# Context load moved from SyncE's DMA queue to ScalarE's, behind the table load

## The chip, the cores and the metric

One Trainium2 chip, all 8 NeuronCores. The same program runs on every core on its own slice of the tokens; the cores don't talk to each other. The metric is the device time of the slowest core in microseconds (us), lower is better. Times of single instructions are from one profiled execution.

## The reference

What is computed, for x of (2, 2048, 512), a context of (2, 128, 512) and a key mask of (2, 1, 128), all in float32:

```python
h = layernorm(x)
Q, K, V = h @ W_Q, ctx @ W_K, ctx @ W_V          # 512 x 512 weights, split into 16 heads of 32
scores = einsum("bhqd,bhkd->bhqk", Q, K) / sqrt(32);  scores[masked keys] = -inf
x = x + (softmax(scores) @ V) @ W_O
h = layernorm(x)
x = x + mx_quantize(h) @ mx_quantize(W_F).T + bias   # FP6 E2M3 grid, one scale for 32 values
```

## The kernel before

Each core takes 512 tokens as four tiles of 128 rows (x1, index i) and the 128 context rows of its batch entry. Everything is written by hand: five engine programs, each in the order in which its calls stand at the end of its block, joined by semaphores. An engine that waits holds everything behind it in its own order.

SyncE (lines 304 to 344) issues all loads of tokens, context and weights at the start, without a wait between them, in this order: token tile 0, tile 1, the context (line 308), tile 2, W_K part 0, W_Q part 0, tile 3, W_K parts 1 and 2, W_Q part 1, W_K part 3, W_Q parts 2 and 3, then the feed-forward weight, W_V, W_O and the bias. A part is 256 KB, 128 rows of 2 KB; the last three weights are 1 MB each. A transfer runs on up to 16 DMA engines. ScalarE issues one DMA, the 128 bytes of the key mask (load_mask, line 516), and then loads its activation table by an exponential of one column (load_table, line 521), which waits for a constant that GpSimd writes (mhalf, line 363). Its next work is the copy of the transposed tile 0 (xT_high(0), line 513), which waits for TensorE.

The chain at the start of the kernel is: token tile i lands; VectorE takes its statistics (x_stats, line 746; x_moments, line 750; x_variance, line 754), GpSimd raises the variance to the power -1/2 (token_rstd, line 381), VectorE normalises (x_norm, line 759), TensorE transposes (xT, line 1019), ScalarE and VectorE split the result into a high and a low part (lines 513 and 690). VectorE's order in this stretch is

```python
x_stats(0); valid_diagonal(); first_valid(); x_moments(0); pick_matrix(); x_variance(0)
x_stats(1); same_heads(); x_norm(0); remainder_rows(); x_moments(1); x_variance(1); x_norm(1)
x_stats(2); x_moments(2); x_variance(2); mask_column()
```

so the statistics of tile 1 stand ahead of the normalisation of tile 0. TensorE runs seven warm-up products (line 1024), then xT(0), the product that transposes the context and replaces its masked rows (context, line 1050, waits for the context's landing and for pick), xT(1), and then keys(0), the first quarter of the product with W_K (line 1065), which waits for ctxT (copied by ScalarE, line 513), for mask_bias (VectorE's mask_column, line 710) and for the landing of W_K part 0. The rest of TensorE's order (the other key and query products, scores, the weighted values, the projection with W_O, the feed-forward product) follows behind keys(0).

The context buffer ctx_sb is written by this one load, and long after the context product VectorE uses it again for the reciprocals of the softmax sums.

Of the kernel before, what the change touches and what calls it, by code (L numbers as in the profile page):

```python
# [32 lines left out]
def attention_ffn(nc, x, ctx, mask, w_q, w_k, w_v, w_o, w_f, bias, out):  # L33
# [26 lines left out]
    def by_k(w):  # L60
        return w.rearrange("(k p) n -> p k n", p=P)

    def col(c):
        return slice(c * P, (c + 1) * P)

    with ExitStack() as es:
        def sb(name, shape, dt=F32):
            return es.enter_context(nc.sbuf_tensor(name, shape, dt))

        def sem(name):  # L70
            return es.enter_context(nc.semaphore(name))
# [32 lines left out]
        ctx_sb = sb("ctx_sb", [P, D])  # L104
# [62 lines left out]
        def by_chunk(b):  # L167
            return b.rearrange("p (c t) -> p c t", c=KC)
# [25 lines left out]
        ctx_in = sem("ctx_in")  # L194
# [107 lines left out]
        @block.sync  # L302
        def _(sp):
            def load_tokens(i):
                sp.dma_start(x1[:, i, :], x_tile[i]).then_inc(x_in[i], 16)  # L305

            def load_context():
                sp.dma_start(ctx_sb[:], ctx).then_inc(ctx_in, 16)

            def load_keys(k):  # L310
                sp.dma_start(wk_raw[:, k, :], by_k(w_k)[:, k, :]).then_inc(wk_in[k], 16)

            def load_queries(c):
                sp.dma_start(wq_raw[:, c, :], q_chunk[c]).then_inc(wq_in[c], 16)

            def load_ffn():
                sp.dma_start(wf_raw[:], by_k(w_f)).then_inc(wf_in, 16)

            def load_values():
                sp.dma_start(wv_raw[:], by_k(w_v)).then_inc(wv_in, 16)  # L320

            def load_projection():
                sp.dma_start(wo_raw[:], by_k(w_o)).then_inc(wo_in, 16)

            def load_bias():
                sp.dma_start(bias_rows[:], bias.rearrange("(o n) -> o n", o=1).to_broadcast([P, D])).then_inc(
                    bias_in, 16)

            load_tokens(0)
            load_tokens(1)  # L330
            load_context()
            load_tokens(2)
            load_keys(0)
            load_queries(0)
            load_tokens(3)
            load_keys(1)
            load_keys(2)
            load_queries(1)
            load_keys(3)
            load_queries(2)  # L340
            load_queries(3)
            load_ffn()
            load_values()
            load_projection()
            load_bias()

            for n, (i, columns, _) in enumerate(out_parts):
                sp.wait_ge(o_ready, n + 1)
                sp.dma_start(out_tile[i][:, columns], x1[:, i, columns]).then_inc(stored, 16)
            sp.wait_ge(stored, 16 * len(out_parts))  # L350
# [160 lines left out]
        def _(act):  # L511
            def copy(dst, src, ready, scale=1.0):
                nc.scalar.activation(dst, src, ACT.Copy, scale=scale).then_inc(ready, 1)  # L513

            def load_mask():
                nc.scalar.dma_start(m_u8[:], mask).then_inc(mask_in, 16)

            def load_table():
                act.wait_ge(mhalf_ready, 1)

                nc.scalar.activation(warm[:], mhalf[:], ACT.Exp).then_inc(table_loaded, 1)
# [6 lines left out]
            def context_turned():  # L528
                act.wait_ge(ctxT_full, 1)
                copy(ctxT[:], by_chunk(bank_ctx), ctxT_ready)  # L530
# [6 lines left out]
            def xT_high(i):  # L537
                act.wait_ge(xT_full, i + 1)
                copy(xnT[0][:, :, col(i)], by_chunk(bank_xT[i]), xnT_hi)
# [77 lines left out]

            load_mask()
            load_table()
            xT_high(0)  # L620
            context_turned()
            xT_high(1)
# [761 lines left out]
```

## Time and profile before

| | us |
|---|---|
| median of 3 runs | 79.65 (79.48 to 79.70) |
| profiled execution, its own time | 79.61 |
| its span, slowest core (core 6) | 77.9 |
| spans of the eight cores | 76.9 to 77.9 |
| TensorE busy | 73.1 (94%) |
| VectorE, GpSimd, ScalarE busy | 54.0, 44.2, 42.5 |
| DMA, main queue | 4320 packets, 7.87 MB, 34.0% of 16 engines' span |

The span runs from the first to the last instruction of a core; the time of the execution holds what lies around it as well. Busy shares are of the span. The DMA engines work from about 1.7 to 27 us on the loads and again at the end on the stores.

### The profile page before, as it was taken

Reading aid. Unit: us, or ns where it says so; the run is one execution under the profiler, and the core shown is the slowest. Engines: PE = TensorE matmul, PEld = TensorE weight load, DVE = VectorE, ACT = ScalarE, POOL = GpSimd, SP = SyncE. Lnnn points to the kernel's source line nnn. Section 1 sums busy time; section 2 is a strip of 40 time slices with the busy share of each in tenths; the row PEclk is TensorE's granted clock in tenths of the full one; section 3 lists DMA queues with packets and bytes.
Section 4 is the critical chain, followed back from the end, with each engine's and each line's share of the span. In section 5 each row is a group of like instructions: output and inputs, shape, how many; then the busy total and the mean of one; then the engine's idle time right before and its main releaser. Section 6 shows DMA issues by size and latency. Waiting matters only on the chain.

```text
span 77.9 us, 1736 instructions; the slowest of 8 cores (76.9 to 77.9 us)
## 1 busy us (share of the span) xinstructions
PE 73.1 (94%) x659; PEld 53.5 (69%) x659; DVE 54.0 (69%) x126; ACT 42.5 (55%) x72; POOL 44.2 (57%) x67
## 2 busy tenths in 40 slices
PE   2999969999999999999999999999999999999960
PEld 0646959999888775536655645687788868778950
DVE  2396885543899988995755769994588897430960
ACT  3400477484110587648979797261978988552000
POOL 6423019569803994198815174007878997889500
PEclk9999999999999999999999999999999999999998
DMA  0999799999999200000000000000000000300244
GB/s 17 240 176 296 84 386 394 368 301 338 280 258 320 57 0 0 0 0 0 8 0 8 0 0 8 0 0 4 0 4 0 0 8 0 134 1 0 95 168 141
DMA packets 4330, 7.97 MB, mean 102 GB/s; under 512 B 354, under 2 KB 610, under 8 KB 4322
## 3 DMA queue, kind: packets, MB, share of 16 engines
q1 hardware_dynamic: 4320, 7.87, 34.0%
q8 instruction: 5, 0.08, 0.4%
q14 instruction: 3, 0.02, 0.1%
q10 hardware_dynamic: 2, 0.00, 0.0%
HBM read 6.82 MB, written 1.05 MB: 101 GB/s over the span
## 4 chain that ended last, share of the span: by engine, by line
PE 83%; DMA 10%; SPq 2%; DVE 1%; issue 1%
PE scores L1203 15%; PE scores L1093 11%; DMA wk_raw<-in_L_xattn_W_K 10%; PE scores L1234 7%; PE bank L1234 7%; PE bank L1108 5%; PE bank L1019 5%; PE bank L1065 5%; PE scores L1136 5%; PE bank L1152 5%; PE bank L1122 4%; PE bank L1165 4%; PE bank L1079 4%; SPq L305 2%; PE scores L1165 1%; PE scores L1139 1%
## 5 line engine op out<-in xcount | busy, mean ns | idle before, releaser
L779 DVE TENSOR_REDUCE row_max<-bank 128x4 f32<-128x512 f32 x16 | 10.5, 683 | 1.3 <-PE bank L1108 1.2
L406 POOL TENSOR_TENSOR ratio<-wf_raw,rscl 128x512 f32<-128x512 f32 x4 | 4.2, 1050 | 12.1 <-DVE rscl L804 12.1
L554 ACT ACTIVATE grid<-ratio 128x512 fp8e4<-128x512 f32 x8 | 5.0, 629 | 6.2 <-POOL ratio L406 6.2
L381 POOL TENSOR_TENSOR rstd<-veps,mhalf 128x1 f32<-128x1 f32 x8 | 4.4, 554 | 5.5 <-DVE veps L754 5.5
L391 POOL TENSOR_TENSOR wq_lo<-wq_raw,wq_hi 128x512 fp32r<-128x512 f32 x4 | 5.2, 1294 | 3.4 <-ACT wq_hi L513 3.4
L1108 PE MATMUL bank<-k_diag,q 128*128 128x512 f32 x16 | 7.0, 465 | 0.0
L1203 PE MATMUL scores<-wo_hi,xnT_hi 128*128 128x512 f32 x16 | 6.6, 411 | 0.0
L1203 PE MATMUL scores<-wo_hi,xnT_lo 128*128 128x512 f32 x16 | 6.4, 397 | 0.0
L1203 PE MATMUL scores<-wo_lo,xnT_hi 128*128 128x512 f32 x16 | 6.3, 395 | 0.0
L424 POOL TENSOR_TENSOR wo_lo<-wo_raw,wo_hi 128x512 fp32r<-128x512 f32 x4 | 5.1, 1279 | 2.0 <-ACT wo_hi L513 2.0
L513 ACT ACTIVATE xnT_hi<-scores 128x512 fp32r<-128x512 f32 x4 | 2.4, 596 | 6.6 <-PE scores L1019 6.6
L1024 PE MATMUL bank<-warm_tile 128*128 128x512 bf16 x9 | 4.2, 626 | 1.5 <-DVE warm_tile L693 1.5
L577 ACT ACTIVATE wq_raw<-scores,mask_bias 128x1024 f32<-128x1024 f32 x4 | 4.2, 1111 | 1.1 <-PE scores L1139 1.1
L411 POOL TENSOR_TENSOR wv_raw<-grid,dscl 128x512 f32<-128x512 fp8e4 x4 | 4.2, 1050 | 1.1 <-ACT grid L554 1.1
L1093 PE MATMUL scores<-xnT_hi,wq_lo 128*128 128x512 f32 x12 | 4.7, 396 | 0.0
L1093 PE MATMUL scores<-xnT_lo,wq_hi 128*128 128x512 f32 x12 | 4.7, 395 | 0.0
L1093 PE MATMUL scores<-xnT_hi,wq_hi 128*128 128x512 f32 x12 | 4.7, 395 | 0.0
L1065 PE MATMUL bank<-ctxT,wk_raw 128*128 128x128 f32 x32 | 4.1, 277 | 0.6 <-DMA wk_raw<-in_L_xattn_W_K 0.6
L406 POOL TENSOR_TENSOR ratio<-wq_raw,rscl 128x512 f32<-128x512 f32 x4 | 4.2, 1049 | 0.8 <-DVE rscl L816 0.8
L577 ACT ACTIVATE wv_raw<-scores,mask_bias 128x1024 f32<-128x1024 f32 x4 | 4.2, 1111 | 0.5 <-PE scores L1139 0.5
L1234 PE MATMUL bank<-wf_hi,k_diag 128*128 128x512 f32 x16 | 4.4, 407 | 0.0
L1065 PEld LDWEIGHTS bank<-ctxT,wk_raw 128*128 128x128 f32 x32 | 3.8, 191 | 0.8 <-ACT ctxT L513 0.8
(144 smaller groups left out, 193.8 us busy)
## 6 DMA issues: line engine op xcount, KB each, us to landing
x<-in_x SPq DMA_DIRECT2D x4, 256.0 KB, 4.9
wk_raw<-in_L_xattn_W_K SPq DMA_DIRECT2D x4, 256.0 KB, 8.5
wq_raw<-in_L_xattn_W_Q SPq DMA_DIRECT2D x4, 256.0 KB, 8.6
wf_raw<-in_L_ffn_weight SPq DMA_DIRECT2D x1, 1024.0 KB, 11.4
wv_raw<-in_L_xattn_W_V SPq DMA_DIRECT2D x1, 1024.0 KB, 14.6
wo_raw<-in_L_xattn_W_O SPq DMA_DIRECT2D x1, 1024.0 KB, 16.2
out_x<-x SPq DMA_DIRECT2D x3, 256.0 KB, 2.0
ctx_sb<-in_ctx SPq DMA_DIRECT2D x1, 256.0 KB, 5.3
```

The lines of the kernel that those rows point to most:

```text
L381: nc.gpsimd.tensor_tensor(rstd[at], veps[at], mhalf[:], ALU.pow).then_inc(rstd_ready, 1)
L391: nc.gpsimd.tensor_tensor(wq[1][:, c, :], wq_raw[:, c, :], wq[0][:, c, :].bitcast(F32), ALU.subtract).then_inc(wq_lo[c], 1)
L406: nc.gpsimd.tensor_tensor(blocks(ratio[:, m % 2, :]), blocks(src), per_block(rscl[:, m, :]), ALU.mult).then_inc(ratio_ready, 1)
L424: nc.gpsimd.tensor_tensor(wo[1][:, c, :], wo_raw[:, c, :], wo[0][:, c, :].bitcast(F32), ALU.subtract).then_inc(wo_lo[c], 1)
L554: nc.scalar.activation(grid[:, m % 2, :], ratio[:, m % 2, :], ACT.Copy, bias=-TIE, saturate=False).then_inc(grid_ready, 1)
L577: nc.scalar.activation(probs_by_chunk[c % 2][:, 2 * two:2 * two + 2, :], bank_st[two][:], ACT.Exp, bias=mask_bias[:], scale=SCALE).then_in ...
L779: nc.vector.tensor_reduce(row_max[:, i, c // 2, c % 2:P:DH], bank_mx[n % 3].rearrange("p (h k) -> p h k", k=P), AX_X, ALU.max).then_inc(mx ...
L1065: last = nc.tensor.matmul(bank_kT[:, col(c)], wk_raw[:, k, col(c)], ctxT[:, k, :], start=k + c == 0, stop=k == KC - 1, skip_group_check=True)
L1093: last = nc.tensor.matmul(bank_q[c], wq[a][:, c, col(k)], xnT[b][:, k, :], start=k == 0 and n == 0, stop=k == KC - 1 and n == 2)
L1108: nc.tensor.matmul(bank_mx[n % 3], q2[:, 0, c, col(i)], k_diag[:, c, :, :].rearrange("p h k -> p (h k)"), start=True, stop=True).then_inc( ...
L1203: last = nc.tensor.matmul(bank_wo[i], attnT[a][:, k, col(i)], wo[b][:, k, :], start=k == 0 and n == 0, stop=k == KC - 1 and n == 2)
L1234: last = nc.tensor.matmul(ff[:, columns], xdT[a][i % 2][:, k, :], wf[b][:, k, columns], start=(a, b, k) == (0, 0, 0), stop=(a, k) == (1, K ...
```

## The change

The context's load is taken out of SyncE's list, where it stood third, and put into ScalarE's, behind the exponential that loads the table and ahead of the first copy. Its semaphore, its destination and the wait of the context product stay as they were.

```diff
@@ SyncE
-            def load_context():
-                sp.dma_start(ctx_sb[:], ctx).then_inc(ctx_in, 16)
...
             load_tokens(0)
             load_tokens(1)
-            load_context()
             load_tokens(2)
             load_keys(0)
@@ ScalarE
+            def load_context():
+                nc.scalar.dma_start(ctx_sb[:], ctx).then_inc(ctx_in, 16)
...
             load_mask()
             load_table()
+            load_context()
             xT_high(0)
             context_turned()
```

## Rows read from the trace of the kernel before

**Rows 1.** Spans of the cores, with the mean granted TensorE clock
```profile
core 1: 77.1 us, clock 1.000
core 3: 77.8 us, clock 1.000
```

**Rows 2.** The chain of waits of core 6: start us, length us, what
```profile
2.64 7.81 DMA wk_raw<-in_L_xattn_W_K
```

**Rows 3.** DMA issues of core 6, tiles 0 and 1, context, tile 2; us to landing
```profile
x<-in_x SPq DMA_DIRECT2D x1, 256.0 KB, 2.9
...
x<-in_x SPq DMA_DIRECT2D x1, 256.0 KB, 3.7
...
ctx_sb<-in_ctx SPq DMA_DIRECT2D x1, 256.0 KB, 5.3
...
x<-in_x SPq DMA_DIRECT2D x1, 256.0 KB, 6.2
```

**Rows 4.** Timeline of core 6, first DMA issues and ScalarE: start us, length us, instruction
```profile
0.79 0.51 ACTq L516 DMA_DIRECT2D m_u<-in_mask_Bx1xS_bk  x1
...
1.33 1.28 ACT L521 ACT_TABLE_LOAD   x1 [1.33 <-PEq L1376]
...
1.70 0.42 SPq L308 DMA_DIRECT2D ctx_sb<-in_ctx  x1
1.85 0.10 POOL L363 MEMSET mhalf<- 128x1 f32 x1
...
1.99 0.32 DVE L697 CAST m_row<-m_u 1x128 f32<-1x128 uint8 x1 [0.54 <-DMA m_u<-in_mask_Bx1xS_bk]
...
2.63 0.20 ACT L521 ACTIVATE warm<-mhalf 128x1 f32<-128x1 f32 x1
...
8.11 0.60 ACT L513 ACTIVATE xnT_hi<-scores 128x512 fp32r<-128x512 f32 x1 [5.28 <-PE scores L1019]
```

**Rows 5.** Timeline of core 6, VectorE and TensorE up to keys(0)
```profile
4.07 3.15 PE L1024 MATMUL bank<-warm_tile 128*128 128x512 bf16 x7
...
5.08 0.68 DVE L746 BATCH_NORM_STATS2 stats<-x 128x6 f32<-128x512 f32 x1
...
6.59 0.23 PEld L1019 LDWEIGHTS scores<-ident,xn 128*128 128x128 f32 x1 [0.28 <-DVE xn L759]
...
7.01 1.06 PE L1019 MATMUL scores<-ident,xn 128*128 128x128 f32 x4
...
7.87 1.65 PE L1050 MATMUL bank<-pick,ctx_sb 128*128 128x128 f32 x8
...
8.38 0.69 DVE L746 BATCH_NORM_STATS2 stats<-x 128x6 f32<-128x512 f32 x1 [0.30 <-DMA x<-in_x]
...
10.59 1.13 PE L1065 MATMUL bank<-ctxT,wk_raw 128*128 128x128 f32 x8 [0.64 <-DMA wk_raw<-in_L_xattn_W_K]
```

**Rows 6.** The same stretch of the timeline on core 3
```profile
5.15 0.69 DVE L746 BATCH_NORM_STATS2 stats<-x 128x6 f32<-128x512 f32 x1 [0.30 <-DMA x<-in_x]
...
7.86 1.91 PE L1050 MATMUL bank<-pick,ctx_sb 128*128 128x128 f32 x8
...
10.46 1.16 PE L1065 MATMUL bank<-ctxT,wk_raw 128*128 128x128 f32 x8 [0.25 <-ACT ctxT L513]
```

**Rows 7.** The same stretch of the timeline on core 1
```profile
6.98 0.60 PE L1019 MATMUL scores<-ident,xn 128*128 128x128 f32 x4
...
7.42 1.06 PE L1050 MATMUL bank<-pick,ctx_sb 128*128 128x128 f32 x8
...
8.02 0.69 DVE L746 BATCH_NORM_STATS2 stats<-x 128x6 f32<-128x512 f32 x1
...
9.28 1.13 PE L1065 MATMUL bank<-ctxT,wk_raw 128*128 128x128 f32 x8 [0.36 <-DVE mask_bias L710]
```

**Rows 8.** The chain of waits of core 5
```profile
9.40 18.05 DMA wo_raw<-in_L_xattn_W_O
```

**Rows 9.** Core 3 by stretches: us, PE, PEld, DVE, ACT, POOL busy, PEclk, DMA share, GB/s
```profile
4.00:5.00 1.00, 1.00 (x4) 0.45 (x5) 0.85 (x6) 0.00 (x0) 0.00 (x0) 1.00 0.26 102
```

## The prediction

> **What bounds the kernel now.** I read the spans of the cores first (core 6 is the slowest, with the page's 77.9 us; two others in [rows 1]), then the chain of waits of the slowest one [rows 2], then the landings of the first transfers [rows 3], and then the timeline of the first 11 us on a slow, a second slow and a quick core [rows 4 to 7]. The reader is to see three things. First, the chain ends in TensorE work that follows on without a pause from keys(0), the first product with W_K, at 10.59 us; so what the change can move is the moment at which keys(0) starts. Second, cores differ in that moment: 10.59 on core 6 (span 77.9), 10.46 on core 3 (77.8), 9.28 on core 1 (77.1). A keys(0) that is 1.2 to 1.3 us earlier goes with a span that is 0.7 to 0.8 shorter, so about 0.6 of a shift between cores is seen at the end, and the other part goes into later waits: on core 5 the chain of waits runs through the load of W_O, which lands at 9.40 + 18.05 = 27.45 [rows 8]. Third, keys(0) has three feeders that end close together: ctxT, mask_bias and the first part of W_K. On core 6 it is the W_K part (landed at 2.64 + 7.81 = 10.45), on core 3 ctxT, on core 1 mask_bias [rows 2, 6, 7].
>
> **What stands ahead of ctxT and mask_bias.** The DMA engines are what is scarce: a transfer of 256 KB that SyncE issues at 1.23 us (token tile 1) takes 3.7 us to land, the context 5.3, tile 2 6.2 and the first part of W_K 7.8 [rows 2, 3]. They land at 4.9, 7.0, 8.4 and 10.45. On VectorE x_stats(1) stands in program order *ahead* of x_norm(0). It starts at 5.08, 0.15 after tile 1 has landed on core 6; on core 3 it starts at 5.15 and has waited 0.30 for that landing [rows 5, 6]. So tile 1 has no slack on the two slowest cores. TensorE has a little: the weights for the transposes of tile 0 are loaded from 6.59 (0.23 long, so it could start at 6.82) and it starts at 7.01, held by the seven warm-up products [rows 5]. The context product follows at 7.87, with the context landed at 7.0: a slack of 0.65 before its first weight load at 7.65, which is 0.22 ahead of the product.
>
> **The change part by part.**
>
> Removed from SyncE: one issue of 0.42 us at 1.70 [rows 4]. Tile 2, the four parts each of W_K and W_Q, tile 3, the rest of the weights and the bias are each issued one place, some 0.45, earlier. I value that at nothing: from issue to landing they take 6 to 8 us, against 0.42 for issuing one, so they wait for DMA engines and not for SyncE. Bounds: 0 to -0.45 us for their landing. The bytes ahead of the first part of W_K are the same (tiles 0, 1, 2 and the context), so its 10.45 stays.
>
> Added to ScalarE: one issue. The only one of that queue, the mask's, took 0.51; ScalarE's next work after the table load and the warm-up exponential is at 8.11, after 5.28 us of idleness [rows 4]. That hides the issue completely; uncovered it would be 0.5 us. No wait is added, and nothing is queued behind it but that copy at 8.11.
>
> When does it issue? The lower bound is the start of the exponential's wait being over: mhalf is written at 1.85 + 0.10 = 1.95. The upper one is the end of the exponential, 2.63 + 0.20 = 2.83 [rows 4]. The row on the table load leans to the lower end: it started at 1.33, before mhalf was written, so the exponential's wait doesn't hold ScalarE's sequencer at the line's begin, and a DMA needs only the sequencer. I take 2.0. The mask's byte row needed 0.79 to 1.99 = 1.20 from issue to being used [rows 4], so the first context rows are at the DMA engines by 3.2 at the latest, and by 4.0 for the late issue.
>
> The Trainium skill's page "Perfetto Trace Analysis", section "Per-engine timelines", lets a sequencer go on to decode once it has pushed an instruction into the wait queue. By that rule alone the issue would come at about 1.4, before the wait is over; the context would then meet tile 0 as well, and the sum below would be some 0.2 larger.
>
> What does it meet there? Before, the order on SyncE's queue was tile 0, tile 1, context. At 3.2 on core 6 tile 0 has not fully landed (0.79 + 2.9 = 3.7 is its landing [rows 3]), so tile 1 is nearly all outstanding. Each of the 16 engines holds 8 rows of tile 1 and 8 of the context (128 rows each), now in two queues. If it takes them in turn, the last row of tile 1 goes one row ahead of the last of the context instead of eight ahead. Two bounds follow for tile 1's landing on core 6: 4.9, as now, and 7.0, where the context lands now. I take 6.7 (7.0 less one or two rows of eight in a stretch of 2.1 us), because taking turns puts it at the far end; the context itself stays at 7.0.
>
> The sum, on core 6 (core 3 beside it; its context lands 0.1 later):
> - x_stats(1): 6.7 + 0.05 = 6.75 instead of 5.08, +1.67 (core 3: about 6.85 for 5.15, +1.70).
> - x_norm(0) is moved as much: the weight load is at 6.59 + 1.67 = 8.26, the first transpose at 8.49 for 7.01, +1.48 [rows 5]. TensorE idles from 7.2 to 8.5.
> - The context product: four transposes to it take 0.85 on the slow cores (7.01 to 7.86) and 0.44 on core 1 (6.98 to 7.42); the product is 1.91 on core 3 and 1.06 on core 1 [rows 6, 7]. These are TensorE's two clock levels, 1.2 and 2.4 GHz. The copy of ctxT and the hand-over are 0.69 (core 3: 9.77 to 10.46). So keys(0) could start at 8.49 + 0.44 + 1.06 + 0.69 = 10.68 at the high level and at 8.49 + 0.85 + 1.91 + 0.69 = 11.94 at the low one. Before, the level rose somewhere in 9.2 to 9.8 on the slow cores; in between I get about 11.2.
> - mask_bias: x_stats(2) to keys(0) is 8.02 to 9.28 = 1.26 on core 1 [rows 7]. Without the tile-2 wait of 0.30, x_stats(2) was due at 8.08 on core 6 [rows 5], now at 9.75, so keys(0) is not before 11.0.
> - keys(0): 11.2 for 10.59 and 10.46, +0.6 to +0.8. The W_K part (10.45) no longer holds it. The quick cores are moved by more (core 1 to about 10.9 to 11.0), and end beside the slow ones.
>
> At the end of the program: between 0.6 of it, as between the cores, and all of it, since nothing after keys(0) on core 6 waits for long. I take all of +0.7. The profiled execution took 79.61 around a span of 77.9, and the median of the runs is 79.65; so 79.61 + 0.7 = 80.3. Own range of this case: 79.9 (0.35 at the high level, 0.43 on core 3) to 81.1 (+1.5, the low level throughout).
>
> **The rivals.**
>
> *Served in whole shares: no change.* If an engine finishes its eight rows of tile 1 before it turns to the other queue, tile 1 lands as now, the context behind it as now, and every row up to keys(0) stays: 79.6. For it: the landings come in the order of issue. Against it: an engine that is still on tile 0 at 3.2 would put the context ahead of tile 1, and that is the late engine, which sets the landing.
> The Trainium skill's "DMA: Bandwidth & Descriptors", section on queues, rings and completion order, has an engine go round its queues and change only at packet boundaries, a packet being typically 9 to 17 descriptors. With eight rows to a transfer and engine, that is this rival; no row of the kernel before shows two queues at work together.
>
> *Late issue: the context itself is late.* Issued at 2.83, its rows come at 4.0, when most of tile 1 is through, and share with tile 2. Tile 1 moves by 0.1 to 0.3, the context goes from 7.0 to near tile 2's 8.4. The product starts at about 8.4 instead of 7.87, +0.5; on core 3 that is +0.4 at keys(0), on core 6 the W_K wait takes most. About 79.9.
>
> *Clock: slower still.* TensorE now works without a gap from 4.07 to past the context product on the slow cores, and then the level rises. A gap of 1.3 us at 7.2 may postpone the rise. Two us more at the low level cost 1.0 (the product's 1.91 against 1.06 is the ratio). It decides once tile 1 is late by more than 1 us: 81.3.
>
> *Two queues move more: faster.* From 4 to 5 us the DMA engines of core 3 were busy at 0.26 and moved 102 GB/s, a hole in the stream [rows 9]. If that is a hole in SyncE's queue alone, the context goes through in it, and all that follows lands 0.3 to 0.5 earlier; the 0.64 us for which core 6 waited for W_K [rows 5] shrink, core 3's ctxT sets the end with 77.8, and x_stats(1) is no later. About 79.3. Against it: engines that are slow by memory would stall both queues.
>
> **How the numbers follow.** Tile 1 late 0.42 (80.3), whole shares 0.23 (79.6), two queues faster 0.19 (79.3), context late 0.12 (79.9), clock 0.04 (81.3). A measurement of this kernel tells from no change what is over 0.3%, 0.24 us: faster 0.19, same 0.23 (with what each neighbour spills over the line cancelling), slower 0.58. The range, 79.25 to 81.2, takes in the first four cases but for their tails; the likeliest one's own is 79.9 to 81.1.
>
> **What would show it.** ScalarE's issue at about 2.0, not 2.8. Tile 1 landing at 6 to 7 us and x_stats(1) waiting for it 1 us or more; the transposes of tile 0 at 8.2 to 8.7; keys(0) fed by mask_bias or ctxT at 11.0 to 11.5 on all cores. If tile 1 lands at 4.9 and x_stats(1) stays at 5.1, the step on turns is wrong and with it the forecast; if the context lands at 8 or later, the late issue is right; if W_K's first part lands well ahead of 10.4 on all cores, the two queues move more. What would upset everything is a tile 1 that is on time with a time that is slower all the same.

## The result and the profile after

The changed kernel takes 81.4 us (median of 10 runs, 81.24 to 81.79) against 79.7 for the kernel before in the same session (10 runs, nine of them 79.48 to 80.09 and one 81.44); the ratio is 1.0218, with a 95% interval of 1.0192 to 1.0244. It is slower by 1.7 us, where +0.7 was forecast, and it lies above the range's end of 81.2. Ratios here leave out disturbed executions, those more than 1.5% above the fastest of the same kernel or with one half of the cores slowed; on the one chip on which e5_late, e10_early_before and e11_early_after ran all were disturbed (the kernel before took 82.81 there), so those three are read by stretches of their profiles and against that chip's runs alone.

Spans and mean granted clock of the changed kernel's cores (the kernel before: [rows 1]):

```profile
core 0: 77.8 us, clock 1.000
core 1: 77.1 us, clock 1.000
core 2: 78.2 us, clock 1.000
core 3: 78.3 us, clock 1.000
core 4: 78.1 us, clock 1.000
core 5: 77.9 us, clock 1.000
core 6: 79.5 us, clock 1.000
core 7: 77.5 us, clock 1.000
```

One core stands apart: seven cores end by 78.3, some 0.4 later than before, and core 6 another 1.2 later. That isn't chance of this one execution. In all 11 executions of the changed kernel whose core spans are recorded, one to four cores lie at 79.1 to 80.1 and all others at 78.4 or below, with nothing between; the time of the program is that of the cores apart. They are 24 of 88 core spans. In 45 executions of the kernel before, recorded beside the experiments on three other chips, one core span of 360 is at 79.1 or above.

The timeline of core 6 shows where that core's time goes (start us, length us, instruction; answers [rows 4, 5]):

```profile
2.00 0.37 ACTq L515 DMA_DIRECT2D ctx_sb<-in_ctx  x1
...
5.08 0.68 DVE L746 BATCH_NORM_STATS2 stats<-x 128x6 f32<-128x512 f32 x1
...
7.01 1.06 PE L1019 MATMUL scores<-ident,xn 128*128 128x128 f32 x4
...
8.65 2.05 PE L1050 MATMUL bank<-pick,ctx_sb 128*128 128x128 f32 x8 [0.59 <-DMA ctx_sb<-in_ctx]
...
10.49 1.06 PE L1019 MATMUL scores<-ident,xn 128*128 128x128 f32 x4
...
11.39 1.91 PE L1065 MATMUL bank<-ctxT,wk_raw 128*128 128x128 f32 x8
```

And the same four groups of products on core 3, which is not apart (answers [rows 6]):

```profile
7.00 1.06 PE L1019 MATMUL scores<-ident,xn 128*128 128x128 f32 x4
...
9.01 1.13 PE L1050 MATMUL bank<-pick,ctx_sb 128*128 128x128 f32 x8 [0.94 <-DMA ctx_sb<-in_ctx]
...
9.97 0.60 PE L1019 MATMUL scores<-ident,xn 128*128 128x128 f32 x4
...
10.82 1.16 PE L1065 MATMUL bank<-ctxT,wk_raw 128*128 128x128 f32 x8 [0.25 <-ACT ctxT L509]
```

The reader is to see four things. The context is issued at 2.00, as forecast. x_stats(1) still starts at 5.08: tile 1 is not late. The context product waits, on core 6 until 8.65 for 7.87 before, on core 3 until 9.01 for 7.86. And on core 6 TensorE does that product, the transposes of tile 1 and keys(0) at half speed: 2.05 for 1.13, 1.06 for 0.60 and 1.91 for 1.16. That is the lower of its two levels, 1.2 GHz for 2.4, though the mean granted clock reads 1.000 for this core: on these rows the length of an instruction of known shape shows the level and that column doesn't. On core 3 the transposes of tile 0 ran at the low level too (1.06), but after a longer pause the product runs at the high one: there the level rose during the pause. On core 6 it rose only toward the end of keys(0), whose 1.91 us compare with 2.07 at the low level throughout (e6_gap, below); before the change it rose there during the context product (1.65, [rows 5]). keys(0) is through at 13.30 on core 6 and at 11.98 on core 3, a difference of 1.3, and the spans differ by 1.2.

The landings on core 6, us from issue (tile 1; then tile 2 and the context; before: [rows 3]):

```profile
x<-in_x SPq DMA_DIRECT2D x1, 256.0 KB, 3.7
...
x<-in_x SPq DMA_DIRECT2D x1, 256.0 KB, 5.4
ctx_sb<-in_ctx ACTq DMA_DIRECT2D x1, 256.0 KB, 6.5
```

Tile 1 takes the same 3.7 as before. Tile 2, issued at 1.70 now, lands at 7.1, about where the context was (7.0), and the context at 8.5, about where tile 2 was (8.4). On core 6 the two have changed places, and on all eight cores tile 2 now lands ahead of the context. The chain of waits says the same (start us, length us, what; before it ran through W_K's first part, [rows 2]):

```profile
2.00 6.52 DMA ctx_sb<-in_ctx
8.52 0.14 issue
8.65 2.05 PE bank L1050 x8
```

### The profile page after: what moved, and what is told of

It is laid out like the page before. It is cut to its first block, busy times and chain, and to the rows that moved or that the text cites. A ratio compares the mean times of both kernels' runs of the same rounds, so it can differ in the third digit from the quotient of the medians.

```text
span 79.5 us, 1736 instructions; the slowest of 8 cores (77.1 to 79.5 us)
## 1 busy us (share of the span) xinstructions
PE 74.8 (94%) x659; PEld 54.7 (69%) x659; DVE 53.8 (68%) x126; ACT 42.4 (53%) x72; POOL 44.2 (56%) x67
## 3 DMA queue, kind: packets, MB, share of 16 engines
HBM read 6.82 MB, written 1.05 MB: 99 GB/s over the span
## 4 chain that ended last, share of the span: by engine, by line
PE 86%; DMA 8%; ACT 1%; ACTq 1%; DVE 1%; issue 0%
PE scores L1203 14%; PE scores L1093 11%; DMA ctx_sb<-in_ctx 8%; PE scores L1234 7%; PE bank L1234 7%; PE bank L1065 6%; PE bank L1108 5%; PE bank L1019 5%; PE scores L1136 5%; PE bank L1152 4%; PE bank L1122 4%; PE bank L1165 4%; PE bank L1079 4%; PE bank L1050 3%; PE scores L1019 2%; PE scores L1165 1%
## 5 line engine op out<-in xcount | busy, mean ns | idle before, releaser
L779 DVE TENSOR_REDUCE row_max<-bank 128x4 f32<-128x512 f32 x16 | 10.5, 684 | 1.3 <-PE bank L1108 1.2
L402 POOL TENSOR_TENSOR ratio<-wf_raw,rscl 128x512 f32<-128x512 f32 x4 | 4.2, 1049 | 12.1 <-DVE rscl L804 12.1
L690 DVE TENSOR_TENSOR xnT_lo<-scores,xnT_hi 128x512 fp32r<-128x512 f32 x4 | 2.7, 687 | 3.7 <-ACT xnT_hi L509 3.7
L1065 PE MATMUL bank<-ctxT,wk_raw 128*128 128x128 f32 x32 | 4.9, 310 | 0.0
L1065 PEld LDWEIGHTS bank<-ctxT,wk_raw 128*128 128x128 f32 x32 | 4.6, 224 | 0.2 <-ACT ctxT L509 0.2
```

The source lines that it names most:

```text
L402: nc.gpsimd.tensor_tensor(blocks(ratio[:, m % 2, :]), blocks(src), per_block(rscl[:, m, :]), ALU.mult).then_inc(ratio_ready, 1)
L779: nc.vector.tensor_reduce(row_max[:, i, c // 2, c % 2:P:DH], bank_mx[n % 3].rearrange("p (h k) -> p h k", k=P), AX_X, ALU.max).then_inc(mx ...
L1065: last = nc.tensor.matmul(bank_kT[:, col(c)], wk_raw[:, k, col(c)], ctxT[:, k, :], start=k + c == 0, stop=k == KC - 1, skip_group_check=True)
```

## The experiments

**e1_order: the kernel before, with the context fourth on SyncE's queue.**

```diff
-            load_context()
             load_tokens(2)
+            load_context()
```

> The kernel before, with the context fourth instead of third on SyncE's queue (behind token tile 2); ScalarE issues only the mask. Theory A (place in the order): what costs is only that the context's rows go out behind tile 2; the context then lands at about 8.1 to 8.4 here too, the context product waits for it 0.3 to 1.0 us on nearly all cores, and the time is 81.2 to 81.5, as after the change. Rival B (two queues): the second queue itself costs, by taking turns with tile 2 and W_K; with one queue the context lands not later than tile 2 did before (7.7 to 8.4), keys(0) starts 0.3 us later at most on the slow cores, and the time is 79.7 to 80.2.

Measured: 79.95 us against 80.01, ratio 0.9986 (0.9953 to 1.002) over seven of ten executions: no difference. The context did land late, at 7.7 to 8.9 on the eight cores. On core 0, where the pause is the longest, it landed 6.7 us after an issue at about 2.2:

```profile
9.02 1.13 PE L1050 MATMUL bank<-pick,ctx_sb 128*128 128x128 f32 x8 [1.33 <-DMA ctx_sb<-in_ctx]
```

Each theory misses in part: A has the landing and not the time, B the time and not the landing. The context is late with one queue as well, so the second queue is not needed for that, and it costs nothing measurable as long as no core stands apart. The slowest core of this profile is at 78.2. But the three other executions took 81.3 to 81.5 with one core at 79.5 to 79.7 each. So the late context has at most a small price of its own, and with some chance a large one.

**e2_ahead: the changed kernel with the context's issue ahead of the table load.**

```diff
             load_mask()
-            load_table()
             load_context()
+            load_table()
```

> The changed kernel with the context's issue on ScalarE ahead of the table load instead of behind it: issued at 1.31 instead of 2.00, between SyncE's issues of tile 1 (1.23) and tile 2 (1.70). Theory A (the order of issue over both queues sets the order of service): the context lands as in the kernel before (5.7 to 7.4), no wait at the context product, 79.6 to 79.8. Rival B (engines take turns between the queues as soon as both have work): tile 1 lands at 6 to 7, x_stats(1) starts 1 us or more late, 80.3 or more. Rival C (anything in ScalarE's queue is late by some 0.7 us against SyncE's): the context lands 0.3 to 0.7 later than before, 79.9 to 80.5.

Measured: 81.69 us (four executions), ratio 1.019 (1.0135 to 1.0245). Here tile 1 is what is late, as in the forecast for the change itself. Landings on core 1 (us from issue at the end), tile 1 and the context:

```profile
x<-in_x SPq DMA_DIRECT2D x1, 256.0 KB, 6.2
ctx_sb<-in_ctx ACTq DMA_DIRECT2D x1, 256.0 KB, 6.3
```

And the same core's timeline:

```profile
7.43 0.69 DVE L746 BATCH_NORM_STATS2 stats<-x 128x6 f32<-128x512 f32 x1 [2.15 <-DMA x<-in_x]
...
8.76 1.11 PE L1019 MATMUL scores<-ident,xn 128*128 128x128 f32 x4 [1.47 <-DVE xn L759]
```

Tile 1 (issued at 1.23) and the context (1.30) land together at 7.4 to 7.6 on this core. Over the eight cores tile 1 lands at 5.0 to 7.5, and the context 0.2 to 0.4 behind it on each: two transfers whose issues overlap in time share the engines, and the first waits nearly as long as the second. Of the five cores where tile 1 landed at 7.1 or later, four have keys(0) at 11.2 to 11.6 with the products at the high level and end at 78.6 to 79.0; the fifth, core 1, does the context product in 1.92 and ends at 80.0. Rival B holds for this kernel.

**e5_late: the changed kernel with the context's issue held until the statistics of tile 0.**

```diff
+                act.wait_ge(f_stat, 1)
                 nc.scalar.dma_start(ctx_sb[:], ctx).then_inc(ctx_in, 16)
```

> The changed kernel with the context's issue held on ScalarE until the first statistics of tile 0 are done (about 4.5 us); by then SyncE has issued tiles 0 to 3, W_K parts 0 to 2 and W_Q part 0, and most of these rows are still queued. Theory A (engines take turns between the two queues once the rows are there): the context lands at 7.5 to 9, well ahead of W_Q part 0 and tile 3. Rival B (service in the order of issue over both queues, as a single line): the context lands behind W_K part 2, at 12 or later, keys(0) not before 14, and the time is 84 or more.

The timeline of core 6, with the issue and the wait at the product:

```profile
4.19 0.37 ACTq L516 DMA_DIRECT2D ctx_sb<-in_ctx  x1
...
12.01 2.04 PE L1051 MATMUL bank<-pick,ctx_sb 128*128 128x128 f32 x8 [3.94 <-DMA ctx_sb<-in_ctx]
```

Its DMA row on the same core, between those of the two SyncE loads issued just before it (W_K part 2, at 4.06) and just after it (W_Q part 1, at 4.54); the last figure is again us from issue:

```profile
wk_raw<-in_L_xattn_W_K SPq DMA_DIRECT2D x1, 256.0 KB, 8.0
ctx_sb<-in_ctx ACTq DMA_DIRECT2D x1, 256.0 KB, 7.7
wq_raw<-in_L_xattn_W_Q SPq DMA_DIRECT2D x1, 256.0 KB, 9.3
```

The context lands at 11.9, beside the W_K part issued 0.13 ahead of it (12.1), behind all that SyncE had issued earlier (the last of it at 11.0) and ahead of the W_Q part (13.8); on the other cores it lands at 12.3 to 12.8. 89.17 us (three executions) against 82.81 on that chip. After a pause of 3.9 to 4.7 us the context product took 2.04 or 2.05 on all eight cores. Theory A is refuted: an empty second queue gets no turn ahead of a long first one. Rival B holds: over both queues, service follows the order of issue, give or take the loads issued right beside it.

**e9_tile2_behind: the changed kernel with tile 2's issue held until the table is loaded.**

```diff
             load_tokens(1)
+            sp.wait_ge(table_loaded, 1)
             load_tokens(2)
```

> The changed kernel with SyncE's issue of tile 2, and all behind it, held until ScalarE's warm-up exponential is through (2.83), so that the context is issued between tile 1 and tile 2 again, though from ScalarE's queue. Theory A (the rows of a transfer reach the DMA engines in the order of issue over both queues, and what was issued close together shares): tile 1 lands at 4.1 to 5.2, the context at 5.7 to 7.4, no wait at the context product, 79.6 to 80.1, no difference from the kernel before. Rival B (the second queue itself is slow): the context lands at 8 or later and the time is 81 or more.

Measured: 79.99 us against 79.96, ratio 0.9988 (0.995 to 1.0027) over eight of ten executions: no difference from the kernel before. The two others took 81.30, with a core at 79.6, and 85.86, with one at 84.1; of 18 executions of the kernel before on that chip one took 82.19, with a core at 80.5. The context lands at 5.1 to 7.3 on the eight cores, and no context product waits for it. The context's row of core 6 reads 4.6 us to landing, so it is there at 6.6, from ScalarE's queue:

```profile
ctx_sb<-in_ctx ACTq DMA_DIRECT2D x1, 256.0 KB, 4.6
```

Theory A holds, B falls: the second queue is not slow by itself. Put between tiles 1 and 2 in time, it costs nothing.

**e4_wait and e6_gap: the kernel before, its transfers untouched, the context product made to wait.**

```diff
                 pe.wait_ge(ctx_in, 16)
+                pe.wait_ge(x_in[2], 16)      # e4_wait; in e6_gap: pe.wait_ge(wk_in[0], 16)
```

> The kernel before with one more wait: the context product also waits for tile 2's landing (7.7 to 8.4), no transfer is moved. Theory A (the late start of the context product is the whole cause, with its clock loss): 80.5 to 81.5, with one or more cores at a low level until keys(0) is through. Rival B (the shifted transfers of W_K, W_Q and tile 2 matter too): a smaller loss, 79.8 to 80.3, since these land as before.

> The kernel before, its transfers untouched, with one more wait at the context product: for the first part of W_K (lands at 8.2 to 10.5). TensorE pauses for 0.6 to 2 us after the transposes of tile 0. Theory A (a pause there postpones the rise of the clock level on part of the cores, and such a core sets the end): in nearly every run one core or more lies at 79.3 or above, 81.5 to 82.5. Rival B (the pause costs its length less the slack at keys(0)): 80.3 to 81.0 and no core apart from the others.

e4_wait took 79.78 and 80.23 in two executions without a core apart, and 81.03 and 81.08 in two with one at 79.3 each; with so few it has no verdict. e6_gap took 82.29, ratio 1.0267 (1.0203 to 1.0332), and had cores at 80.0 or above in every execution. In the profiled execution the product waited 0.8 to 1.7 us on the eight cores. Its slowest core, 6:

```profile
9.60 2.05 PE L1051 MATMUL bank<-pick,ctx_sb 128*128 128x128 f32 x8 [1.47 <-DMA wk_raw<-in_L_xattn_W_K]
11.44 1.06 PE L1019 MATMUL scores<-ident,xn 128*128 128x128 f32 x4
12.33 2.07 PE L1066 MATMUL bank<-ctxT,wk_raw 128*128 128x128 f32 x8
```

The same picture as on core 6 after the change, with no transfer moved: pause, then product, transposes and keys(0) at the low level. Theory A. The core is at 81.2, while its neighbours with 9.8 and 9.7 for the start of the product are at 79.2 and 79.1.

**e3_filled, e7_gap_filled, e8_filled4: warm-up products in the pause.**

```diff
             xT(0)
+            keep_warm(2)      # e3_filled, on the changed kernel; 4 in e8_filled4, and in e7_gap_filled on e6_gap
             context()
```

> The changed kernel with two more warm-up products between xT(0) and the context product (0.86 us at the low clock level), into the gap in which TensorE waits for the context. The landings are not changed. Theory A (two terms: the wait itself, some 0.6 us, and on one to four cores a rise of the clock level that the gap postpones, 1.1 to 1.3 us on these cores, which are the slowest): the cores at 79.1 and above go, all spans lie at or under 78.5, and the time is 80.1 to 80.4. Rival B (the wait alone): the filled gap changes nothing, 81.2 to 81.6.

> e6_gap with four warm-up products (1.7 us at the low clock level, 0.9 at the high one) ahead of that wait, so that TensorE works through the pause. The context product starts as late as there or later. Theory A (clock): the apart cores go and the time falls below that of e6_gap by 0.5 to 1.2 us. Rival B: the same as e6_gap or slower by up to 0.3, since products are added and none removed.

> The changed kernel with four warm-up products between xT(0) and the context product instead of a pause; two of them left part of the pause open. The context product then starts at 8.7 to 9.6 on all cores, up to 0.8 later than in the changed kernel. Theory A (two terms, the wait and a postponed rise of the clock level): spans of the cores within 77.8 to 78.9 with none apart at 79.1 or above, 80.2 to 80.9, faster than the changed kernel's 81.4 in spite of the later start. Rival B (no clock term): 81.4 to 82.0.

e3_filled settles nothing: 81.65, interval 1.006 to 1.0236. Of its four executions one was at 80.64 with all cores at or under 78.9, two had two cores each at 79.2 to 80.4, and in the profiled one a core was apart for another reason, W_O landing at 29.7 us:

```profile
9.74 19.95 DMA wo_raw<-in_L_xattn_W_O
```

With four products it is clear. e7_gap_filled took 81.25 (ratio 1.015, 1.0089 to 1.0211) against e6_gap's 82.29, with the context product no earlier and all eight of them at 1.05 to 1.13 us; three of its four executions lie at 81.06 to 81.41, below all four of e6_gap (81.80 to 82.95), and the fourth took 83.87 with one core at 82.1. e8_filled4 took 80.76 (1.0099, 1.0062 to 1.0136) with seven executions within 0.4 us. Three of its 56 core spans are at 79.1 or 79.2, which the expectation had excluded, but they end a continuous spread and no core is apart. The slowest core of its profile is core 6 with 78.9; the timeline of it:

```profile
9.78 1.13 PE L1050 MATMUL bank<-pick,ctx_sb 128*128 128x128 f32 x8 [1.03 <-DMA ctx_sb<-in_ctx]
...
11.60 1.16 PE L1065 MATMUL bank<-ctxT,wk_raw 128*128 128x128 f32 x8 [0.25 <-ACT ctxT L509]
```

The context product starts 1.1 later here than on core 6 after the change, and the core ends 0.6 *earlier*, since its products run at the high level (1.13 for 2.05). All eight context products of this execution took 1.05 to 1.13. On core 6 the level had risen during the transposes of tile 0 (0.84 us for 1.06 in full at the low level), so there the 1.03 us of waiting that the four products left open did no harm. Adding work whose result is not used, with no transfer moved, makes the program faster than the changed kernel. A wait alone can't give that; the clock level can.

**e12_tile1_first: the changed kernel, transposes of tile 1 ahead of the context product.**

```diff
             xT(0)
-            context()
             xT(1)
+            context()
```

> The changed kernel with TensorE's transposes of tile 1 ahead of the context product instead of behind it, and ScalarE's copies in the same order, so that real work stands in the pause instead of warm-up products. Tile 1 is normalised at 8.1, so the pause falls from 0.3 to 1.1 us to two short ones of at most 0.3 and 0.5. Theory A (wait and postponed clock rise are two terms): the cores apart at 79.1 and above become rare, 79.9 to 80.5, and faster than with the four warm-up products (80.76), since the work counts. Rival B (the wait alone, 1.7 us): keys(0) still waits for ctxT, 81.2 or more.

Measured: 80.42 us against 79.64, ratio 1.0081 (1.0051 to 1.0111) over six of nine executions, which have no core above 78.8. The three others took 82.0 to 83.6, with one or two cores at 79.7 to 81.8 each: 4 core spans of 72 where the change had 24 of 88. These are rarer than the change's and up to 1.7 longer, and no profile shows their cause. In the six the change costs 0.6 us (0.4 to 0.9). That is an upper bound for the wait: in this order ctxT stands behind the transposes of tile 1, and keys(0) starts at 10.8 on average, against 10.4 on the seven cores not apart after the change. As an estimate from the spans after the change, some 0.4 of its 1.7 us is the wait (78.3 for 77.9 on the slowest core not apart) and some 1.2 to 1.3 the clock level.

**e10_early_before and e11_early_after: two warm-up products moved ahead.**

```diff
-            first_warm(2)
+            first_warm(3)
             mask_column()
             mask_spread()
+            keep_warm(1)
             valid_before()
-            keep_warm(6)
+            keep_warm(5)
```

> The kernel before with two of its warm-up products moved ahead: three instead of two at the start, one behind the mask's spread, five instead of six behind valid_before; the number of products is the same. Theory A (the small one-row products between 2.5 and 4.1 us keep the clock level down): the level rises before the context product on all cores, the product takes 1.1 us instead of up to 1.9, keys(0) at 9.3 to 10.4, 79.2 to 79.5. Rival B (the landings of W_K and W_O set the slowest core anyway): 79.6 to 79.9, no difference.

> The changed kernel with the same two warm-up products moved ahead. Theory A (a pause at 7.9 to 8.9 is harmful only where the clock level hasn't risen before it): no core apart from the others, spans up to 78.4, 79.8 to 80.3, most of the change's 1.7 us given back. Rival B (the rise can't be had earlier): as after the change, 81.2 to 81.6, with a core at 79.1 or above in every run.

83.01 for e10 and 83.27 for e11 beside 82.81 for the kernel before on that chip. The level does not rise earlier: the context product takes 1.06 to 1.92 us on the eight cores of e10_early_before, for 1.06 to 1.91 before. On cores 4 to 7, where the granted clock was 0.98 or more, a core of e11_early_after is at 80.6 to 80.8 in four of nine executions, and none of the kernel before is above 79.2 in eleven. In the profiled execution it is core 6:

```profile
9.04 2.05 PE L1050 MATMUL bank<-pick,ctx_sb 128*128 128x128 f32 x8 [0.73 <-DMA ctx_sb<-in_ctx]
...
11.77 1.87 PE L1065 MATMUL bank<-ctxT,wk_raw 128*128 128x128 f32 x8
```

The rise of the level can't be had earlier in that way. The times of these two can't settle small effects. No kernel of this study beats the kernel before.

## Why the prediction was wrong

Its sign was right, its size was not, and the step that carried the sum failed: tile 1 was not late, the context was, and the clock level did the larger part. The prediction named this outcome itself as what would upset it, a tile 1 on time with a time that is slower all the same.

- *The issue at 2.0*: right, 1.99 or 2.00 on all cores. ScalarE's sequencer went on to the DMA once mhalf was written, 0.64 us before the exponential ran (2.64 on core 6). The Trainium skill's "Perfetto Trace Analysis", section "Per-engine timelines", lets it go on before the wait is over; that would be an issue at about 1.4, and the trace does not agree: in this kernel the DMA came some 0.04 us behind the write of mhalf (1.96) on every core, which fits an open wait that held it, while the table load that was running did not. No run moved mhalf to test it.
- *SyncE's earlier issues are worth nothing*: wrong in the end, though not in the way that it was bounded. Tile 2, moved up to 1.70, was now issued 0.30 ahead of the context; it landed at 6.4 to 8.3 for 7.6 to 8.4 before, and the context behind it. I had priced the place that the other transfers gain and not the place that the context loses.
- *Engines take turns between the queues, so tile 1 lands at 6.7*: this is the step that failed. Tile 1 landed at 4.1 to 5.2, as before, and x_stats(1) started at 4.8 to 5.2. e5_late and e9_tile2_behind show what holds in its place: service goes by time of issue over both queues, so what came late was the context, at 7.1 to 8.9 behind tile 2. Sharing occurs between transfers whose issues overlap (e2_ahead: tile 1 and the context, issued 0.07 apart, land 0.2 to 0.4 apart). After the change the context overlapped with tile 2 (issued 1.70 to 2.1, against 2.00 to 2.37): on three of the eight cores these two landed within 0.2 us of each other, on none in e1_order, where one queue issued them in turn. The working from a late tile 1 to a late keys(0) was sound (11.2 forecast, 11.2 to 11.6 on four cores of e2_ahead), but it belongs to that kernel.
- *The context stays at 7.0*: wrong, 7.1 to 8.9. The rival "late issue" had this, with 8.4, though for another reason (an issue at 2.83). Its price for keys(0) on the cores not apart was about right: +0.6 from a mean of 9.8 before to 10.4 after, on core 3 10.82 for 10.46. In the time this term has an upper bound in e12_tile1_first, +0.6, and a lower one in e1_order, 0.
- *Whole shares*, the rival that the Trainium skill's "DMA: Bandwidth & Descriptors", section "Queues, rings and completion order", gives, by which an engine goes round its queues packet by packet: e5_late does not agree. A context that stood alone in its queue at 4.19 waited until 11.9, where one turn would have brought it in at about the next landings.
- *Clock*: the term that was mis-sized most. I gave it 0.04 and 1.0 us, tied to a late tile 1, and left it out of the likeliest sum. Its price was nearly right (1.3 at keys(0) and 1.2 in the span, core 6 against core 3) and its chance was not: the pause came from the context, and with eight cores, of which the slowest counts, a mishap that met 24 of 88 cores met every execution. That this rival's 81.3 lies beside the measured 81.4 is luck in part: it is +0.7 for a late tile 1, which did not come, and +1.0 for the clock, where the runs show some 0.4 for a late context and some 1.2 to 1.3.
- *Two queues move more*: nothing of it. The first part of W_K landed at 8.0 to 9.5 (8.2 to 10.5 before), W_O at 25.0 to 26.8 (24.9 to 27.5 before); the means differ by 0.1 and 0.2. The sign that the prediction set for this rival, the W_K part well ahead of 10.4 on all cores, came true without it: 10.45 was core 6's alone (8.69 after the change), and the other cores had 8.2 to 9.4 before it.

What stays open: e1_order, with waits for the context of 0 to 1.33 us in its profile, had a core apart in 3 of 10 executions (3 of 80 core spans); the change, with 0 to 0.96 us, in 11 of 11 (24 of 88). The context product starts at 8.33 on average there and at 8.61 here, which goes the right way but looks small for such a step. So the length of the pause alone does not tell what it costs. e6_gap shows that a pause does it with no transfer moved, but that nothing else is at work after the change is argued and not shown. What makes the rise fail on one core and not on another with a longer pause (core 6 and core 3 above) is not settled either. And the cores apart in executions that were not profiled are taken to be held back by the clock level because their spans fit; only the profiled ones show it.

## What to carry to other kernels

In these runs a transfer moved to another queue lost its place not to what stood ahead of it in its new queue, but to all that either queue issued earlier in time: compare issue times, before and after, of both the moved transfer and those that close up behind it. A pause of TensorE just before its clock level rises can cost much more than its length, and where the slowest of eight cores counts, a chance of one in four per core comes to nine in ten for the program (an estimate from 24 of 88, with the cores taken as independent). Before forecasting, look at the length of equal matmuls on all cores, and keep other work ready for the place where the pause would fall.

## What was not expected of the hardware

- Service over two queues by time of issue: issued at 4.19 and alone in its queue, a 256 KB load landed 7.7 us later (e5_late).
- Overlapping issues share: issued 0.07 us apart, two loads landed at 7.4 and 7.6 on core 1, where the first landed at 4.1 to 5.2 when the next load was issued 0.47 behind it (e2_ahead, against the kernels before and after the change).
- In each of the four profiled core timelines of a core held back by the clock (the change, e6_gap, e5_late, e11_early_after; core 6 in all) the pause ended in a context product of 2.04 or 2.05 us against 1.13, after transposes at the low level. Transposes at the low level alone did not bring it: core 3 after the change had them too. With the pause filled, no core of e8_filled4 was apart.
- The mean granted clock of a core read 1.000 with three groups of products at half speed.
